# Combinations of the state in ones and twos on VectorE's list, products that wait by their own counts, and an output layer in chunks of 512 nodes

## What was changed

VectorE no longer forms combinations in the blocks `mix(0)` to `mix(3)`; single operations of them are placed between biases and state updates, and buffers `CF` are chosen by `MIX_SLOT`. ScalarE's high parts and SyncE's transposes follow that order, combination 0 now with chunk 0's state. In `step_sums` each wait for a transpose stands one product further down, and the last two pairs of products wait for other counts of `u_sum`. The output layer goes by chunk: hidden products of chunk 0 come before the last `hg(3)`, the others alternate with row tiles, over four PSUM banks instead of two, with a float32 buffer `OG` of its own.

```diff
+        OG = at(DQ_O + 12288, 2 * CH, F32).rearrange("p (b n) -> p b n", b=2)
...
-        MIXED = (1, 4, 5, 8)
+        MIX_SLOT = (0, 0, 1, 0, 1, 0, 1, 0)
...
                     if c == 0:
                         turn_state(0, back_in[0])
+                        turn_mix(0, HN[:, 0:4, :, P:2 * P], back_in[0])
                     elif c == 1:
                         turn_state(0, back_in[1])
                         turn_state(1, back_in[1])
-                        turn_mix(0, HN[:, 0:4, :, P:2 * P], back_in[1])
-                        for m in range(3):
-                            turn_mix(1 + m, SR[:, m, 0:4], back_in[2])
+                        turn_mix(1, SR[:, 0, 0:4], back_in[1])
                     elif c == 2:
-                        turn_state(0, back_in[3])
+                        turn_state(0, back_in[2])
+                        turn_mix(2, SR[:, 1, 0:4], back_in[2])
+                        turn_mix(3, SR[:, 2, 0:4], back_in[3])
                         turn_mix(4, HN[:, 8:12, :, P:2 * P], back_in[3])
...
                 pe.wait_ge(tt_done, 6)
-                pe.wait_ge(back_in[1], step * 16 * 6)
                 for j in range(2):
                     pe.wait_ge(rz_act, step * (4 * NC) - K * 2 + 2 * j + 2)
                     product_7(j, 0, h0)
-                pe.wait_ge(back_in[2], step * 16 * 6)
+                pe.wait_ge(back_in[1], step * 16 * 6)
                 pe.wait_ge(t1_done, TH // 2)
                 for j in range(2):
                     pe.wait_ge(h_act, step * (K * NC) - K + j + 1)
                     product_5(j, 0, h0)
-                pe.wait_ge(back_in[3], step * 16 * 4)
+                pe.wait_ge(back_in[2], step * 16 * 4)
                 for j in range(2):
                     product_1(step, j, h0, h1).then_inc(p1_mm, 1)
+                pe.wait_ge(back_in[3], step * 16 * 4)
                 for j in range(2):
                     product_7(j, h0, h1).then_inc(p7_mm, 1)
...
-                    pe.wait_ge(u_sum, done * 3 + 4 + 2 * j)
+                    pe.wait_ge(u_sum, done * 3 + 1 + j)
                     product(1 + 2 * j, state_rows(1, 1), combined(2, j), 0, TH).then_inc(q_mm[0], 1)
                 for j in range(2):
-                    pe.wait_ge(u_sum, done * 3 + 3 + 2 * j)
+                    pe.wait_ge(u_sum, done * 3 + 4 + 2 * j)
                     product(6 + j, mixed_rows(2), edges(1, 1, j), 0, TH).then_inc(q_mm[0], 1)
+            def output_hidden(c):
+                pe.wait_ge(new_hi, ((STEPS - 1) * NC + c + 1) * K)
+                pe.wait_ge(new_lo, ((STEPS - 1) * NC + c + 1) * K)
+                for k2 in range(K):
+                    if c:
+                        pe.wait_ge(o1_act, K * (c - 1) + k2 + 1)
+                    for k in range(K):
+                        for a, b in PARTS:
+                            mm = t_.matmul(PS[:, 6 + k2, :], WO1[:, a, k, k2 * P:(k2 + 1) * P],
+                                           HT[:, b, k, c * CH:(c + 1) * CH], start=(k == 0 and a == b == 0),
+                                           stop=(k == K - 1 and a == 1))
+                    mm.then_inc(o1_mm, 1)
+            def output_rows(c):
+                pe.wait_ge(o1_lo, K * (c + 1))
+                for t in range(4 * c, 4 * c + 4):
+                    if t >= 4:
+                        pe.wait_ge(o2_x, t - 3)
+                    rows_tensor(PS[:, t % 4, 0:D], QT, WO2, t, D, (ones[:, :], brow)).then_inc(o2_mm, 1)
...
                 if not last:
-                    pe.wait_ge(back_in[0], (step + 1) * 16 * 2)
+                    pe.wait_ge(back_in[0], (step + 1) * 16 * 4)
                     for j in range(2):
                         product_1(step + 1, j, 0, h0)
+                else:
+                    output_hidden(0)
                 hg(3)
...
+            output_hidden(1)
...
+            pe.wait_ge(rz_act, STEPS * 4 * NC)
+            output_rows(0)
+            output_hidden(2)
+            output_hidden(3)
+            for c in range(1, NC):
+                output_rows(c)
...
+            def output_high(c):
+                for k2 in range(K):
+                    n = K * c + k2
+                    act.wait_ge(o1_mm, n + 1)
+                    if c:
+                        act.wait_ge(o1_lo, n - 1)
+                    a_.activation(OG[:, k2, :], PS[:, 6 + k2, :], ACT.Tanh, scale=1.0 / PR,
+                                  bias=b_col[:, 7 * K + k2:7 * K + k2 + 1]).then_inc(o1_act, 1)
+                    act.wait_ge(o1_act, n + 1)
+                    a_.activation(QT[:, 0, k2, c * CH:(c + 1) * CH], OG[:, k2, :], ACT.Copy, scale=ST)\
+                        .then_inc(o1_hi, 1)
...
                 def tanh(c):
                     for k2 in range(K):
+                        if c == 3 and k2 == 1:
+                            mix_high(4)
...
-                def mix_high(c):
-                    if last:
-                        return
-                    first = MIXED[c - 1] if c else 0
-                    for n in range(first, MIXED[c]):
-                        act.wait_ge(mix_f, step * 8 + n + 1)
-                        a_.activation(CT[n][:, 0, :], CF[:, (n - first) % 2, :], ACT.Copy).then_inc(mix_hi, 1)
+                def mix_high(*parts):
+                    if not last:
+                        for n in parts:
+                            act.wait_ge(mix_f, step * 8 + n + 1)
+                            a_.activation(CT[n][:, 0, :], CF[:, MIX_SLOT[n], :], ACT.Copy).then_inc(mix_hi, 1)
...
                 rs_high(2)
+                mix_high(0)
                 tanh(1)
                 new_high(1)
                 gates(3)
                 rs_high(3)
-                mix_high(0)
-                mix_high(1)
+                mix_high(1, 2)
                 tanh(2)
                 new_high(2)
-                mix_high(2)
+                mix_high(3)
+                if last:
+                    output_high(0)
                 tanh(3)
                 new_high(3)
-                mix_high(3)
+                if last:
+                    output_high(1)
+                mix_high(5, 6, 7)
                 product_copy(0)
...
+            def output_low(c):
+                for k2 in range(K):
+                    sync(o1_hi, K * c + k2 + 1)
+                    v.scalar_tensor_tensor(QT[:, 1, k2, c * CH:(c + 1) * CH], OG[:, k2, :], ST,
+                                           QT[:, 0, k2, c * CH:(c + 1) * CH], ALU.mult, ALU.subtract)\
+                        .then_inc(o1_lo, 1)
+            def output_add(c):
+                if c == 0:
+                    sync(x_back, 16)
+                for t in range(4 * c, 4 * c + 4):
+                    sync(o2_mm, t + 1)
+                    v.scalar_tensor_tensor(OB[:, t, :], PS[:, t % 4, 0:D], 1.0 / PR, XF[:, t, :], ALU.mult, ALU.add)\
+                        .then_inc(o2_x, 1)
             def gates_vector(step):
...
+                def between(gate, c):
+                    if gate == 1 and c == 2:
+                        mix_three(0, 0)
+                    if gate == 2 and c == 1:
+                        mix_low(0)
+                    if gate == 1 and c == 3:
+                        mix_one(1, 1)
+                    if gate == 2 and c == 2:
+                        mix_low(1)
+                    if gate == 2 and c == 3:
+                        mix_three(4, 2)
...
                             sync(q_mm[0], K * NC)
                             combine_corner(bank)
+                        if k2 == 0 and step < STEPS - 1:
+                            between(gate, c)
...
                     bias(1, c, rz_mm, step * (4 * NC) + 4 * c + K, rz_deg)
+                    if c == 3 and step < STEPS - 1:
+                        mix_two(2, 1)
...
                     bias(2, c, h_mm, base, h_deg)
+                    if c == 3 and step < STEPS - 1:
+                        mix_low(3)
+                        mix_low(4)
...
+                def slot_free(n, slot):
+                    if step * 8 + n:
+                        sync(mix_f, step * 8 + n)
+                    before = max([m for m in range(n) if MIX_SLOT[m] == slot] + [-1]) + 1 + step * 8
+                    if before:
+                        sync(mix_hi, before)
+                        sync(mix_lo, before)
+                def mix_low(n):
                     sync(mix_hi, step * 8 + n + 1)
-                    v.tensor_tensor(CT[n][:, 1, :], CF[:, slot, :], CT[n][:, 0, :], ALU.subtract)\
+                    v.tensor_tensor(CT[n][:, 1, :], CF[:, MIX_SLOT[n], :], CT[n][:, 0, :], ALU.subtract)\
                         .then_inc(mix_lo, 1)
-                def mix(c):
-                    if step == STEPS - 1:
-                        return
-                    n = MIXED[c - 1] if c else 0
-                    done = step * 8 + n
+                def mix_three(n, c):
                     sync(new_f, step * (K * NC) + K * (c + 1))
-                    if done:
```

(48 more changed lines are left out.)

## What the kernel has to compute

```python
for _ in range(5):
    s_in = state @ in_W.T + in_b
    s_out = state @ out_W.T + out_b
    a_in = Af @ s_in
    a_out = AfT @ s_out
    a = concatenate([a_in, a_out, state], axis=-1)
    r = sigmoid(a @ r_W.T + r_b)
    z = sigmoid(a @ z_W.T + z_b)
    joined = concatenate([a_in, a_out, r * state], axis=-1)
    h_hat = tanh(joined @ h_W.T + h_b)
    state = (1.0 - z) * state + z * h_hat
out = tanh(state @ o1_W.T + o1_b) @ o2_W.T + o2_b
x = x + out
```

## Baseline

| what | value |
|---|---|
| device time, median of 3 runs | 1081.82 us (1079.08 to 1083.75) |
| the profiled execution's own time | 1079.22 us |
| its span in the profile | 1077.5 us |
| TensorE matmul busy | 1009.5 us, 94% of the span |
| VectorE busy | 718.0 us, 67% |
| ScalarE busy | 504.9 us, 47% |
| mean granted TensorE clock | 0.99 |
| TensorE's share of the chain that ended last | 72% |

### One profiled run, no edit

How to read it: one execution, slowest core, us unless ns; L and a number is a source line. 1 busy time by engine, 2 the same in 40 slices (tenths; PEclk the granted TensorE clock), 3 DMA queues, 4 the chain that set the end, 5 groups by cost and what they waited for, 6 DMA issues and landing times.

```text
span 1077.5 us, 17396 instructions
## 1 busy us (share of the span) xinstructions
PE 1009.5 (94%) x7221; PEld 588.5 (55%) x7221; DVE 718.0 (67%) x1202; ACT 504.9 (47%) x699; POOL 31.0 (3%) x52
## 2 busy tenths in 40 slices
PE   3879999999899999999999999999999999999988
PEld 2527989999754654754444444344443444344435
DVE  5598999999988551553568546853578247833685
ACT  5558799999561251461234224332344124422334
POOL 4021100000000000000000000000000000000000
PEclk9999999999999999999999999999999999999999
DMA  9910112221130040051003300340014100322002
GB/s 153 115 68 2 42 41 80 87 74 61 50 69 10 2 79 1 1 105 52 1 10 72 56 1 10 45 83 1 1 30 83 25 1 14 75 50 79 1 1 78
DMA packets 106888, 48.66 MB, mean 45 GB/s; under 512 B 90037, under 2 KB 103738, under 8 KB 105786
## 3 DMA queue, kind: packets, MB, share of 16 engines
q1 hardware_dynamic: 103738, 43.36, 16.9%
q0 software_dynamic: 2304, 4.20, 4.0%
q10 hardware_dynamic: 768, 0.00, 0.0%
HBM read 34.88 MB, written 4.26 MB: 36 GB/s over the span
## 4 chain that ended last, share of the span: by engine, by line
PE 72%; DVE 12%; ACT 2%; issue 2%; DVEq 0%
PE ps L797 16%; PE ps L554 15%; PE ps L785 14%; PE ps L789 14%; PE ps L602 5%; PE ps L710 4%; DVE arena L1369 3%; DVE arena L1356 2%; PE ps L686 1%; DVE arena L1299 1%; PE ps L735 1%; DVE arena L1628 1%; PE ps L606 1%; DVE ps L1583 1%; ACT arena L1210 0%
## 5 line engine op out<-in xcount | busy, mean ns | idle before, releaser
L797 PE MATMUL ps<-arena 128*128 128x512 fp8e4 x896 | 195.3, 379 | 4.8 <-DVE ps L1553 4.8
L785 PE MATMUL ps<-arena 128*128 128x512 f16 x720 | 178.8, 385 | 10.6 <-ACT arena L1129 10.6
L1018 ACT ACTIVATE arena<-arena 128x2048 fp8e4<-128x2048 f32 x96 | 183.4, 1988 | 2.1 <-PE ps L710 2.1
L789 PE MATMUL ps<-arena 128*128 128x512 f16 x720 | 175.6, 380 | 0.0
L554 PE MATMUL ps<-arena 128*128 128x512 fp8e4 x768 | 166.2, 379 | 0.0
L797 PEld LDWEIGHTS ps<-arena 128*128 128x128 f16 x896 | 87.3, 98 | 111.5 <-issue 6.8
L710 PE MATMUL ps<-arena 128*128 128x132 f16 x2048 | 126.5, 222 | 6.5 <-DVE arena L1299 6.4
L1583 DVE SCALAR_TENSOR_TENSOR ps<-degb,vcol,ps 128x512 f32<-128x512 f16 x120 | 88.5, 752 | 62.8 <-PE ps L789 62.8
L710 PEld LDWEIGHTS ps<-arena 128*128 128x128 fp8e4 x2048 | 120.9, 98 | 8.4 <-DVE arena L1299 5.9
L785 PEld LDWEIGHTS ps<-arena 128*128 128x128 f16 x720 | 70.8, 99 | 98.4 <-issue 15.9
L554 PEld LDWEIGHTS ps<-arena 128*128 128x128 f16 x768 | 75.2, 98 | 90.0
(11 more groups left out here) (157 smaller groups left out, 992.1 us busy)
## 6 DMA issues: line engine op xcount, KB each, us to landing
arena<-source_scores SPq DMA_DIRECT2D x8, 1024.0 KB, 4.8
arena<-in_adj_t POOLq DMA_DIRECT2D x16, 256.0 KB, 20.4
arena<-arena SPq DMA_TRANSPOSE x160, 2.5
arena<-in_x SPq DMA_DIRECT2D x2, 1024.0 KB, 7.3
residual<-arena SPq DMA_DIRECT2D x1, 2048.0 KB, 7.7
arena<-residual SPq DMA_DIRECT2D x1, 2048.0 KB, 9.1
out<-arena SPq DMA_DIRECT2D x8, 256.0 KB, 2.1
arena<-in_l_r_t SPq DMA_DIRECT2D x3, 256.0 KB, 6.5
```

Source lines behind the costliest of these rows:

```text
L785: t_.matmul(PS[:, bank, :], WQG[gate][:, a, k, o], QT[:, b, k, c * CH:(c + 1) * CH], start=(k == 0 and a == b == 0), stop=False)
L789: mm = t_.matmul(PS[:, bank, :], WSG[gate][:, a, k, o], state[:, b, k, cols], start=False, stop=(k == K - 1 and a == 1))
L797: mm = t_.matmul(PS[:, bank, :], left(i, s), right(i), start=(first and i == i0 and s == 0), stop=(i == i1 - 1 and s == 1), skip_group_che ...
L1018: a_.activation(MS[:, n % NM, :], SBC[h % 2], ACT.Relu, scale=BIG, bias=BIGS[:, h, t:t + 1], saturate=False).then_inc(y_act, 1)
```

## Forecast, written ahead of the run

TensorE was taken to bound the gated stage, so only its idle time and slow matmuls could go: 10.6 + 4.8 + 4.3 + 5.1 = 24.8 us, to 1057 us. With a little allowed for late transposes: 1058 us, range 1052 to 1067.

## On the chip

Run time went down by 2.3%.

| what | before | after |
|---|---|---|
| device time, median | 1080.57 us (4 runs) | 1055.40 us (4 runs, 1054.77 to 1056.51) |
| ratio to before | 1 | 0.9767, 95% interval 0.9753 to 0.9782 |
| the profiled execution's own time | 1079.22 us | 1055.71 us |
| its span | 1077.5 us | 1053.8 us |

The account below looks back on a forecast made before the run.

Parts of the forecast that it names:

- The gap of 2.65 us before the last candidate product closes, 10.6 us in all: Before `hg(3)` in four steps: with one combination per gap, product_1 covers bias and tanh, so 10.6 us of TensorE idle go.
- The products behind the sums need only the first two, 4.8 us: Wait for all four sums, 1.19 us in each of four steps: the product needs only the first one or two; 4.8 us go.
- The matmuls that ran slowly behind three of four gaps, 4.3 us: After three of four first stretches, 24 matmuls would take 5.17 us at full clock instead of 6.61 us; 4.3 us go.
- The output layer by chunks, net 5.1 us with a new wait of 1.7 us: Output layer: 6.8 us of idle time and slow matmuls go, a new wait of 1.7 us behind ScalarE comes; net 5.1 us.
- The way it could have ended slower: transposes so late that products wait for them: Each step: combinations ahead of biases and updates delay state transposes, 7.5 us or more, about 1088 us; chance of slower 0.04.

## Review

### Why the prediction was right

The forecast was that 24.8 us of TensorE's waits and slow matmuls would go, to a time of 1058 us; 1055.4 us was measured, against 1080.6 us before. The main cause is the combinations of the state: in blocks they kept VectorE busy for 6.4 us ahead of the bias of chunk 2's tanh, and TensorE idle for 2.65 us before the last candidate product in each of four steps. With the blocks put back alone the kernel took 1069.05 us, which is 13.7 of the 25.2 us.

- *The gap of 2.65 us before the last candidate product closes, 10.6 us in all.* So it was: 10.6 us idle before, none after, and 10.6 us again with the blocks put back. VectorE's order as its source was shown by a kernel that added eight operations, 4.9 us, ahead of that bias and changed nothing on ScalarE or in the transposes: TensorE waited 1.2 us for the tanh in each step again. The 1.2 us is what was left of 4.9 us after 3.7 us to spare.
- *The products behind the sums need only the first two, 4.8 us.* So it was. There are six sums; the first of these products waited for four and reads one. With the old counts alone the kernel took 1060.17 us, 4.8 us more, and the trace had its four gaps of 1.19 us.
- *The matmuls that ran slowly behind three of four gaps, 4.3 us.* They are gone after the change: all steps take 110.5 us. As a fixed price of the gaps the term did not hold: it was counted in one execution. With the blocks put back, the same gap of 2.65 us was followed by slow matmuls in two of four steps, 6.86 instead of 5.17 us each, 3.4 us. That is 0.9 of the 1.8 us by which this part cost less (13.7 us) than its gaps and slow matmuls in the kernel before would give (15.5 us).
- *The output layer by chunks, net 5.1 us with a new wait of 1.7 us.* With the old output layer alone the kernel took 1060.48 us, 5.1 us more, and the new wait was there, 1.67 us. Between the profiled executions before and after, this part gave 5.1 us up to VectorE's last operation but 4.5 us up to the end, which came 3.25 us behind that operation instead of 2.61 us. This does not go with the output layer: in the six traces the last stretch is 2.61 and 3.52 us with the old layer and 2.59 to 3.51 us with the new one.
- *Left out: the overlap of neighbouring matmuls.* Six matmuls of 512 columns show as 1.46 us, but the next six start 1.30 us behind their start: without a gap, neighbours overlap by 0.16 us. Each idle stretch closed in the steps therefore gave 0.16 us more than its idle time, eight of them 1.3 us.
- *The way it could have ended slower: transposes so late that products wait for them.* It didn't happen, but it was close. In the changed kernel the last transpose of combinations 3 and 4 is issued at 593.67 in the first step. By an estimate from the 2.5 us between issue and landing that the profile gives for these transposes it lands at about 596.2, and the product that needs it starts about 597.3 (48 matmuls of 0.216 us after 586.95): 1.1 us to spare. With 4.9 us more on VectorE's list that product waited 1.6 us in every step.

The forecast time lies 2.6 us above the measured one. Of this, 1.25 us is the starting point, since the 24.8 us were taken from 1081.8 us, the median of three times of the kernel before, and a fourth brought it to 1080.6 us. About 1 us was allowed for late transposes, which did not come. The gain itself, 25.2 us, is within 0.4 us of the sum, and that closeness is partly luck: the overlap left out added 1.3 us, and the end of the profiled execution took back 0.6 us.

The three parts put back one at a time cost 4.8 + 5.1 + 13.7 = 23.5 us of the 25.2 us. They nearly add up because the waits stand in different places of TensorE's list; the 1.7 us left over is no more than slow matmuls cost in one step (1.4 to 1.7 us), but no run shows what it is.

The Trainium skill ("Perfetto Trace Analysis", section "Optimization Strategy") advises to find the gaps of the engine to be sped up and the instruction that ends each. The trace agrees: in a TensorE that was 94% busy stood gaps of 2.65, 1.19, 3.0 and 1.9 us, and closing them gave the time. For three of them the profile names the instruction that ended them; the 3.0 us before the hidden products it puts down to "issue", and there the code tells: the first hidden product waited for every tanh of the last step, the last of which ended at 1047.77, and it started at 1047.87.

The trace's name of a releaser still needs the code. The new wait of 1.67 us, in the timeline of the kernel after (L1123 is the tanh of the output layer, L890 the hidden products):

```profile
1034.30 1.29 DVE L1681 TENSOR_TENSOR arena<-arena 128x512 f16<-128x512 f32 x2
1034.77 0.67 ACT L1123 ACTIVATE arena<-ps,b_col 128x512 f32<-128x512 f32 x1
...
1035.59 0.59 PE L890 MATMUL ps<-arena 128*128 128x512 f16 x2 [1.67 <-DVE arena L1681]
```

The profile names L1681, the low parts of chunk 3's state, which end at 1035.59. But these products are of chunk 2, whose low parts were done at 1026.54; what they wait for by the code is their PSUM bank, freed by the tanh that ends at 1035.44. The two ends lie 0.15 us apart, and no run told them apart.

### What to carry to other kernels

On an engine that works through its list in order, look at what stands ahead of the short operation on which the bounding engine waits: pieces of 0.7 us placed between biases and updates left TensorE no gap in the steps, and the same pieces in blocks cost it 2.65 us per step and in some steps slow matmuls. A wait should count only what its own product reads. Know the slack before adding more: here 3.7 us for the bias but, by the estimate above, only about 1.1 us for the transposes of combinations 3 and 4.

### What the runs showed of the hardware

TensorE's clock after a short idle stretch was not the same each time. Behind gaps of 2.65 us, 24 matmuls took 5.17 us at a granted clock of 1.00 in three of eight cases and 6.58 to 6.86 us at 0.75 to 0.78 in five (the kernel before and the one with the blocks put back, four steps each); behind 3.0 us the hidden products were slow in both kernels that had that gap (12.2 us instead of 10.8); behind 1.2, 1.6, 1.7 and 1.9 us none were. In the kernel before, the weight loads behind the 3.0 us gap show the slow level directly, on TensorE's timeline:

```profile
1049.23 0.15 PEld L939 LDWEIGHTS ps<-arena 128*128 128x128 f16 x1 [0.27 <-issue]
...
1049.65 0.15 PEld L939 LDWEIGHTS ps<-arena 128*128 128x128 f16 x1 [0.28 <-issue]
...
1050.08 0.15 PEld L939 LDWEIGHTS ps<-arena 128*128 128x128 f16 x1 [0.28 <-issue]
```

One load per matmul of 512 columns, 0.43 us apart, is twice the 0.216 us of the same matmuls at full clock: the level of 1.2 GHz against that of 2.4 GHz. The Trainium skill ("TensorE: Matmul & The Clock Gate", "Part 1: The HAM clock gate") says that the clock has these two levels and that its activity monitor runs freely, not in step with the kernel. The trace agrees with the first by its 0.43 and 0.216 us; the second would fit equal gaps that end differently, but no run here was made to test it.
